# FFN row tiles transposed by DMA instead of TensorE, down weights loaded later, and row statistics moved behind the next batch's masks

**Trace summary.** The page is one execution under the profiler, slowest core; times in us unless marked ns, Lnnn a source line. Parts: engine busy times, 40 slices in busy tenths (PEclk is TensorE's granted clock), DMA queues, the critical chain, the costliest instruction groups (busy, mean ns, idle before and its releaser), DMA issues.

```text
span 1243.6 us, 30611 instructions; the slowest of 8 cores (1236.7 to 1243.6 us)
## 1 busy us (share of the span) xinstructions
PE 1193.2 (96%) x12544; PEld 706.4 (57%) x12544; DVE 458.3 (37%) x915; ACT 671.8 (54%) x764; POOL 281.4 (23%) x392
## 2 busy tenths in 40 slices
PE   3898999999999999999999989999999999999997
PEld 2665776867667586776765544444444444444443
DVE  5964333333433334243257456322212221222122
ACT  5977888898888888989966611111211121112111
POOL 4352222222222223210036687200000000010001
PEclk9999999999999999999999999999999999999999
DMA  9964444445544454530042348621542154215401
GB/s 288 292 209 120 159 143 158 158 139 170 160 135 153 140 184 142 182 124 8 7 115 69 90 139 273 201 98 55 169 153 96 57 170 152 92 61 170 153 30 56
DMA packets 70811, 169.99 MB, mean 137 GB/s; under 512 B 24208, under 2 KB 24464, under 8 KB 70672
## 3 DMA queue, kind: packets, MB, share of 16 engines
q1 hardware_dynamic: 70672, 168.04, 41.8%
HBM read 136.55 MB, written 27.26 MB: 132 GB/s over the span
## 4 chain that ended last, share of the span: by engine, by line
PE 90%; DVE 5%; issue 2%; DMA 2%; ACT 0%; POOL 0%; SPq 0%; DVEq 0%; POOLq 0%; ACTq 0%
PE ps L819 27%; PE ps L630 13%; PE ps L841 12%; PE ps L682 11%; PE ps L712 11%; PE ps L618 9%; PE ps L727 4%; DVE bst_sb L923 2%; DMA xt<-x 2%; PE ps L804 1%; DVE rg L1003 1%; DVE on L1007 0%; PE ps L737 0%; DVE bsr L1015 0%; ACT pt L882 0%
## 5 line engine op out<-in xcount | busy, mean ns | idle before, releaser
L882 ACT ACTIVATE pt<-ps 128x1024 bf16<-128x1024 f32 x576 | 528.8, 974 | 105.2 <-PE ps L682 95.1
L819 PE MATMUL ps<-x2t,gu 128*128 128x512 bf16 x1536 | 335.9, 380 | 0.5 <-DVE x2t L1035 0.5
L819 PEld LDWEIGHTS ps<-x2t,gu 128*128 128x128 bf16 x1536 | 150.0, 98 | 179.9 <-issue 2.6
L901 ACT ACTIVATE sil<-ps 128x512 bf16<-128x512 f32 x96 | 57.3, 597 | 294.2 <-PE ps L819 294.2
L712 PEld LDWEIGHTS ps<-vg,pt 128*128 128x128 bf16 x4352 | 169.1, 98 | 61.3 <-ACT pt L882 16.3
L630 PE MATMUL ps<-xatt,wsl 128*128 128x512 bf16 x768 | 196.4, 385 | 2.6 <-DVE kt L949 1.9
L712 PE MATMUL ps<-vg,pt 128*128 128x65 bf16 x4352 | 185.5, 193 | 11.6 <-DVE on L1007 8.4
L682 PE MATMUL ps<-qt,kt 64*128 64x256 bf16 (+1 forms) x2304 | 170.3, 266 | 1.1 <-ACT pt L882 0.8
L1100 DVE TENSOR_TENSOR hT<-sil,ps 128x512 bf16<-128x512 bf16 x96 | 66.1, 688 | 253.0 <-ACT sil L901 253.0
L841 PE MATMUL ps<-wd,hT 128*128 128x512 bf16 x720 | 156.1, 379 | 0.0
L618 PE MATMUL ps<-wsl,xatt 128*128 128x128 bf16 x2048 | 134.4, 220 | 3.1 <-DVE qt L951 3.1
(11 more groups left out here) (57 smaller groups left out, 647.6 us busy)
## 6 DMA issues: line engine op xcount, KB each, us to landing
gu<-gub SPq DMA_DIRECT2D x96, 512.0 KB, 3.3
xt<-x SPq DMA_DIRECT2D x32, 512.0 KB, 6.9
stage<-wqkv SPq DMA_DIRECT2D x24, 512.0 KB, 4.5
stage<-wgate SPq DMA_DIRECT2D x24, 512.0 KB, 6.0
stage<-wup SPq DMA_DIRECT2D x24, 512.0 KB, 6.3
gub<-wbf SPq DMA_DIRECT2D x48, 256.0 KB, 5.5
stage<-wdown SPq DMA_DIRECT2D x24, 512.0 KB, 5.9
rowbuf<-x SPq DMA_DIRECT2D x16, 512.0 KB, 3.9
```

The lines of the kernel that those rows point to most:

```text
L819: m = t.matmul(ps[:, 2 * (n % 2) + w, :], gu[:, n % 4, w, dc, :], x2t[:, c, dc, :], start=(dc == 0), stop=(dc == DC - 1))
L882: a.activation(out=dst, in_=src, func=AF.Exp, scale=0.125)._wait_ge(qk_ok, tile + 1).then_inc(exp_ok, 1)
L901: a.activation(out=sil[:, n % 2, :], in_=ps[:, 2 * (n % 2), :], func=AF.Silu, scale=DEQ).then_inc(silu_ok, 1)
```

**Old kernel.**

| | before |
|---|---|
| time, median of 3 runs | 1245.91 us (1243.55 to 1246.94) |
| profiled execution: time, span of the slowest core | 1245.24 us, 1243.6 us |
| spans of the 8 cores | 1236.7 to 1243.6 us |
| PE, DVE, ACT, POOL busy | 1193.2, 458.3, 671.8, 281.4 us |
| chain that ended last | PE 90%, DVE 5%, issue 2%, DMA 2% |
| L819 gate and up matmuls, L841 down matmuls on that chain | 27%, 12% |
| DMA moved | 169.99 MB |

**Task.**

```python
x = x + layernorm(attn(layernorm(x)))   # attn: rmsnorm*w, q/k/v, causal softmax, sigmoid gate, @ Wout
x = x + layernorm(ffn(layernorm(x)))    # ffn: silu(x @ wg.T) * (x @ wu.T) @ wd.T
```

**Patch.** Row tiles of `xn2` are brought into `x2t` by DMA transposes on the SyncE queue (`x2_to_cols`), the first four ahead of row loads in the last pair, four between the blocks of the first chunk and eight between those of the second and third. TensorE's transposes and VectorE's copies go. GpSimd forms the rows 8 to 15 in the second and third chunk instead of the first. The four parts of the down weights are loaded at blocks 4, 7, 12 and 16 instead of 4, 6, 8 and 10. In the last pair VectorE takes row statistics one batch after the copy, behind that batch's masks; the last projections before the FFN are spread over seven batches instead of four, and row loads move one slot ahead. Cut to its core:

```diff
@@ -98,7 +98,14 @@
-ROWS_BY_SLOT = ((), (), (), (2, 3), (4, 5), (6, 7, 8, 9), (10, 11, 12, 13), ())
+ROWS_BY_SLOT = ((), (), (2, 3), (4, 5), (6, 7), (8, 9, 10), (11, 12, 13), ())
+X2_AHEAD_OF_ROW = {8: 0, 10: 1, 12: 2, 13: 3}
+
+X2_BY_BLOCK = {(0, 3): 4, (0, 6): 5, (0, 8): 6, (0, 11): 7}
+for _c in (1, 2):
+    for _k in range(4):
+        X2_BY_BLOCK[_c, 8 + 3 * _k] = 4 + 4 * _c + _k
+WD_BY_BLOCK = {4: 0, 7: 1, 12: 2, 16: 3}
 UNITS_BY_SLOT = (1, 1, 2, 2, 3, 3, 3, 0)
@@ -106,13 +113,14 @@
 WO_BY_BATCH = {}
-for _j, _first in enumerate((4, 8, 12, 16, 20, 24, 31)):
+for _j, _batches in enumerate(((4, 4, 5, 5, 6, 6, 7, 7), (8, 8, 9, 9, 10, 10, 11, 11),
+                               (12, 12, 13, 13, 14, 14, 15, 15), (16, 16, 17, 17, 18, 18, 19, 19),
+                               (20, 20, 21, 21, 22, 22, 23, 23), (24, 24, 25, 26, 27, 28, 29, 30),
+                               (31, 31, 32, 32, 33, 33, 34, 34))):
     _parts = [(i, h, p) for i in (2 * _j, 2 * _j + 1) for h in range(2) for p in range(2)]
-    for _k in range(4):
-        WO_BY_BATCH[_first + _k] = _parts[2 * _k:2 * _k + 2]
-X2_BY_BATCH = {28: 0, 29: 1, 30: 2, 35: 3}
-STATS2_BY_BATCH = {16 + k: k for k in range(4)}
-NWO_ATT = 28
+    for _b, _part in zip(_batches, _parts):
+        WO_BY_BATCH.setdefault(_b, []).append(_part)
+STATS2_BY_BATCH = {15 + 2 * k: k for k in range(4)}
...
@@ -304,6 +311,10 @@
             eng.wait_ge(oall_ld[slot % 4], 16 * (slot // 4 + 1))
+        def wait_x2(eng, i):
+
+            eng.wait_ge(x2_ld[i % 4], 16 * (i // 4 + 1))
+
         def own_cols(ap_dc, s0, n):
@@ -411,6 +422,12 @@
                              in_=gub[n % HC]).then_inc(gu_ld[n % 4], 16)
+            def x2_to_cols(i):
+                sp.wait_ge(xn2_ok, i + 1)
+                sp.dma_start_transpose(
+                    x2t[:, i // 4, :, (i % 4) * 128:(i % 4) * 128 + 128],
+                    xn2[:, i % 2, :]).then_inc(x2_ld[i % 4], 16)
+
             nf = len(_ffn)
@@ -425,6 +442,8 @@
                         load_gu(n)
                 for i in ROWS_BY_SLOT[j]:
+                    if i in X2_AHEAD_OF_ROW:
+                        x2_to_cols(X2_AHEAD_OF_ROW[i])
                     sp.wait_ge(x1_ok, i - 1)
@@ -452,10 +471,12 @@
                         sp.wait_ge(gu_ok, n - 3)
                         load_gu(n)
-                    if c == 0 and hc in (4, 6, 8, 10):
-                        if hc == 4:
+                    if (c, hc) in X2_BY_BLOCK:
+                        x2_to_cols(X2_BY_BLOCK[c, hc])
+                    if c == 0 and hc in WD_BY_BLOCK:
+                        k = WD_BY_BLOCK[hc]
+                        if k == 0:
                             sp.wait_ge(wo_ok, 2 * NOWN)
-                        k = (hc - 4) // 2
                         sp.dma_start(out=wd[:, 6 * k:6 * k + 6, :],
@@ -552,7 +573,7 @@
                 chain = row_scales(1, i, chain)
                 if i >= 2:
-                    p.wait_ge(tp2_ok, i - 1)
+                    wait_x2(p, i - 2)
                 p.tensor_scalar(xn2[:, i % 2, :], x1[:, i, :], nmean[:, 1, i:i + 1],
@@ -561,7 +582,7 @@
                 if 5 <= i < 9:
                     chain = normalized(i - 5, chain)
-            for i in range(4, NOWN):
+            for i in range(4, 8):
                 chain = normalized(i, chain)
@@ -582,6 +603,9 @@
                                 ALU.mult).then_inc(rs3_ok, 1)
                 chain += 2
+                if i in (3, 7):
+                    for k in range(i + 5, i + 9):
+                        chain = normalized(k, chain)
@@ -730,14 +754,6 @@
                     m.then_inc(wo_ok, 1)
-            def x2_transposes(i, at):
-                t.wait_ge(xn2_ok, i + 1)
-                bank = ps[:, at, :].bitcast(BF16)
-                for dc in range(DC):
-                    m = t.transpose(bank[:, dc * 128:(dc + 1) * 128],
-                                    xn2[:, i % 2, dc * 128:(dc + 1) * 128], identb[:])
-                m.then_inc(tp2_ok, 1)
-
             for tile in range(NTILE, NTILE + 5):
@@ -762,18 +778,7 @@
                         if h == 0 and i % 2 == 0:
                             wait_slot(t, NSB * (NG - 1) + i // 2)
-                        if unit == 24:
-                            t.wait_ge(x2_ok, 3)
                     out_project(i, h, part, wo_bank(unit))
-                if nb in X2_BY_BATCH:
-                    i = X2_BY_BATCH[nb]
-                    if i == 0:
-                        t.wait_ge(wo_ev, 24)
-                    elif i == 3:
-                        t.wait_ge(wo_ev, NWO_ATT)
-                    else:
-                        t.wait_ge(x2_ok, i)
-                    x2_transposes(i, 7)
                 if b >= 1:
@@ -786,17 +791,9 @@
                     for h in range(2):
                         unit = 2 * (NOWN - 3 + hc) + h
-                        if hc == 2:
-                            t.wait_ge(wo_ev, unit - 1)
-                        elif h == 0:
-                            t.wait_ge(x2_ok, 4)
+                        t.wait_ge(wo_ev, unit - 1)
                         for part in range(2):
                             out_project(NOWN - 3 + hc, h, part, 6 - h)
-                elif 5 <= hc <= 16:
-                    i = hc - 1
-                    if i >= 5:
-                        t.wait_ge(x2_ok, i)
-                    x2_transposes(i, 7)
@@ -808,7 +805,8 @@
             for c in range(4):
-                t.wait_ge(x2_ok, 4 * c + 4)
+                for k in range(4):
+                    wait_x2(t, 4 * c + k)
                 for hc in range(HC):
@@ -824,7 +822,6 @@
                 if c == 0:
                     t.wait_ge(wd_ld, 64)
-                    t.wait_ge(x2_ok, NOWN)
                 for k in range(4):
@@ -1018,23 +1015,17 @@
                 return chain + 1
-            def keep_projected(i, h, bank, chain):
+            def keep_projected(i, h, bank):
                 v.wait_ge(wo_ok, 2 * i + h + 1)
                 v.tensor_copy(x1[:, i, h * 512:(h + 1) * 512], ps[:, bank, :]).then_inc(wo_ev, 1)
-                if h == 0:
-                    return chain
+
+            def first_stats(i, chain):
                 v.wait_ge(wo_ev, 2 * i + 2)
                 v.wait_ge(x1_ok, i + 1)
                 return row_stats(1, i, chain, st2_ok)
-
-            def keep_x2(i, bank):
-                v.wait_ge(tp2_ok, i + 1)
-                v.tensor_copy(x2t[:, i // 4, :, (i % 4) * 128:(i % 4) * 128 + 128],
-                              ps[:, bank, :].bitcast(BF16).rearrange("p (d c) -> p d c", d=DC)
-                              ).then_inc(x2_ok, 1)
@@ -1054,23 +1045,23 @@
                         evacuate(g, n)
                 nb = last_pair_batch(b)
+                for i, h, part in WO_BY_BATCH.get(nb - 1, ()):
+                    if (h, part) == (1, 1):
+                        chain = first_stats(i, chain)
+                if nb in STATS2_BY_BATCH:
+                    chain = second_stats(STATS2_BY_BATCH[nb], chain)
                 for i, h, part in WO_BY_BATCH.get(nb, ()):
                     if part == 1:
-                        chain = keep_projected(i, h, wo_bank(2 * i + h), chain)
-                if nb in STATS2_BY_BATCH:
-                    chain = second_stats(STATS2_BY_BATCH[nb], chain)
-                if nb in X2_BY_BATCH:
-                    keep_x2(X2_BY_BATCH[nb], 7)
+                        keep_projected(i, h, wo_bank(2 * i + h))
             chain = normalize_slot(NG - 1, NSB - 1, chain)
                 if hc in (1, 2):
                     for h in range(2):
-                        chain = keep_projected(NOWN - 3 + hc, h, 6 - h, chain)
+                        keep_projected(NOWN - 3 + hc, h, 6 - h)
+                    chain = first_stats(NOWN - 3 + hc, chain)
                 if 1 <= hc <= 12:
                     chain = second_stats(hc + 3, chain)
-                if 5 <= hc <= 16:
-                    keep_x2(hc - 1, 7)
                 return chain
```

More of the change, by code:

```diff
@@ L215, in build_program @@
         xn2_ok = sem("xn2_ok")
-        tp2_ok = sem("tp2_ok")
-        x2_ok = sem("x2_ok")
+        x2_ld = [sem(f"x2_ld{k}") for k in range(4)]
         pool_chain = sem("pool_chain")
```

**Outcome.** The edit saved 1.4% of the run time.

The kernel with the change takes 1228.63 us against 1245.71 us, a ratio of 0.9864 (95% interval 0.9851 to 0.9878), 17 us less. The forecast was 1233 us, with a range of 1228 to 1242. Times are medians of all executions; ratios leave out those in which a die ran at a lower granted clock and took longer.

The account below looks back on a forecast made before the run. The prediction took TensorE to set the time. Transposes 8.3 us, idle time 3.5 us and clock 1 us sum to 12.8 us, with the DMA price hidden, so 1233 us, range 1228 to 1242.

Parts of the forecast that it names:

- all four terms: 16 rows of transposes, 8.3 us; idle time, 3.5 us; clock, 1 us; DMA transposes that should hide behind early weight loads.
- the term for idle time: End of attention: masks ahead of statistics and spread projections give back 3.5 us of TensorE's 5.5 us idle time.
- Transposes: Twelve rows in the FFN, four in the last pair leave TensorE, about 0.52 us each: 8.3 us.
- a third for the exponentials: Only 3.5 of 5.5 us idle time expected back, since ScalarE's exponentials still set part of these batches.
- The last gap before the FFN: End of attention: VectorE does a row's statistics (1.30 us) before the masks, and the last weighted product waits for those masks.
- The clock: After the long gap the granted clock is 0.94 over the stretch, costing some 1.8 us; 1 us expected back.
- The DMA price: 16 transposes of 256 KB, an estimated 4.6 us of queue time each, once in about three blocks; should hide.
- The strongest way to the other side: Wide transposes delay weight loads, TensorE waits about 2 us at each of 12 in FFN: 1257 us; slower chance 0.07.

**Why the prediction held, and which term was mis-sized.**

The prediction said that TensorE sets the time, that 16 rows of transposes at 0.52 us come off its path (8.3 us), that masks ahead of statistics and spread projections give back 3.5 us of idle time and 1 us of clock, and that the DMA transposes hide. The sum was 12.8 us; 17 us were measured. TensorE did set the time, and all four terms came with their sign; the term for idle time was too small, and one of the waits behind it had another cause than the prediction named.

**Main cause of the outcome.** TensorE, which sets the time, lost 8.4 us of transposes and 6.5 us of idle time. The slowest core's trace gains 16.6 us: 8.7 in the last pair (94.6 to 85.9 us), 7.6 in the first FFN chunk (97.4 to 89.8) and 0.3 ahead of both. Of these, 2.2 + 6.2 = 8.4 us are TensorE's transposes (the 6.2 is what the clock leaves of the chunk's 7.6), 6.5 us are idle time in the last pair (7.9 to 1.4) and 1.4 us is the clock of the first two FFN blocks (8.50 to 7.07 us).

**Transposes: right in size, not separable.** 8.4 us against 8.3. But in these runs the four rows in the last pair count only together with the new order. With the DMA transposes and their load schedule alone, statistics where they were and projections packed, the last pair took 94 us as before, and the kernel gained 0.4% instead of 1.4%. Batches without transposes then waited for exponentials (0.4 to 0.5 us) and for the slot's normalization (2.4 us), and the clock over the last pair was 0.96.

**The idle time: the term that was mis-sized.** 3.5 us were forecast, 6.5 came back. The prediction looked at the 60 us around the FFN's start, where TensorE idled 5.5 us, and there 4.0 came back. It left out the 30 us ahead of them, where TensorE idled another 2.5 us: waits of 0.94 and 1.58 us for a normalization that stood behind statistics on VectorE. With the order changed alone, both were gone. It took off a third for the exponentials, and with the projections spread these cost only 0.7 us.

**The last gap before the FFN: another cause for most of it.** The prediction put the wait for the last masks down to the statistics ahead of them. On the slowest core that wait was 0.68 us before the first mask's products and 2.06 us before the second's. The second mask took 2.56 us instead of 0.41, beside a residual add on GpSimd. At 0.41 us, an estimate, it would have ended at 720.84 us, before TensorE was done with the products ahead of it (720.99 us). So some 2 us of the idle time that came back were not the statistics' own time; the change moved the masks mostly clear of the add (0.70 and 0.41 us in the changed kernel), which the prediction did not foresee.

**The parts do not add.** The sum in the prediction treats them as separate. Alone, the new order gained 0.2% (ratio 0.9978) and the DMA side, transposes and load schedule, 0.4% (0.9960); the two together, with the projections packed, 1.1% (0.9891). With the order alone the FFN waited 1.68 us for VectorE's copy of the last transposed row, which the DMA transpose does away with, and a projection waited 0.8 to 2.9 us for a transfer held up behind row loads, which is gone in every run with the earlier row loads. With the DMA side alone the gaps of VectorE's order remained, and after two of them the clock fell. Each part takes away waits that the other leaves.

**The clock: 1.4 us against 1, and larger where the order is undone.** With statistics ahead of masks, and two of them right ahead of a slot's normalization, the changed kernel took 12 us more, of which an estimated 4 us is a clock of 0.96 over a last pair of 97.2 us. A cleaner undoing, with the second statistics in the batches of the kernel before, took 4 us more. So, once statistics stand ahead of the masks, the batches chosen for the second ones cost twice as much as the order does.

**The DMA price: overestimated, as an estimate.** It was put at 4.6 us of queue time for each wide transpose; the trace shows 1.24 us. The strongest way to the other side, 2 us of waiting at each of twelve transposes, did not come about: over the whole FFN of the changed kernel TensorE waits once for a DMA, 0.28 us on one of eight cores.

**What stays open.** The later down weights and the earlier row loads were in every run with DMA transposes and were not tried alone. Of the row loads the traces show that the last slot's transfer is issued 0.09 us after its normalization with them and 3.6 to 5.0 us after it without; what that is worth in the changed kernel was not measured. Packing the projections again cost 3.4 us by the measured ratios, and the length of the last pair explains 1.3 us of it.

**What to carry to other kernels.**

When an engine off the critical path serves a busy TensorE at fixed points (masks, normalizations), put its deferrable work behind the next such point, and never two deferrable pieces right ahead of a point that the busy engine waits for. Look at what other engines do beside such a point: a short mask can be held up by an add elsewhere. Count the idle time over the whole stage in which the mechanism acts, not only where the gap is largest. Test a change of two parts with each part alone: a small gain of either does not tell what both are worth, and undoing an order means undoing the slots that were chosen for it as well.

**What the runs showed of the hardware.**

**VectorE can be held up by GpSimd's residual add.** Most masks take 0.4 us, one took 2.56 us (minimum, median and maximum in ns of the kernel before):

```profile
L988 DVE TENSOR_TENSOR pt<-pt,masks_sb x128: 370/419/2561, 86.0 to 720.4; 128x512 bf16<-128x512 bf16 x128
```

It is the last one before the FFN (720.43 to 722.99 us), and it ran beside a GpSimd add of two SBUF tensors. The timelines of the kernel before:

```profile
720.14 2.85 DVE L988 TENSOR_TENSOR pt<-pt,masks_sb 128x512 bf16<-128x512 bf16 x2
```

```profile
720.24 2.47 POOL L546 TENSOR_TENSOR x<-x,rowbuf 128x1024 f32<-128x1024 f32 x1 [0.21 <-DVE mvr L1018]
```

Even a product of 128x4 elements is held so. In the run with the DMA transposes and load schedule alone it took 1.79 us, where its median is 0.16 us, and ended when GpSimd's add did (705.46 us); the 2.42 us wait of TensorE follows from it:

```profile
703.12 2.34 POOL L567 TENSOR_TENSOR x<-x,rowbuf 128x1024 f32<-128x1024 f32 x1 [0.21 <-DVE mvr L1015]
...
703.68 1.79 DVE L1000 TENSOR_TENSOR rg<-rg,gates_sb 128x4 f32<-128x4 f32 x1
...
706.26 1.04 PE L736 MATMUL ps<-vg,pt 128*128 128x65 bf16 x16 [2.42 <-DVE on L1004]
```

What it costs TensorE shows in the cores of one run, the changed kernel with statistics ahead of masks again. On four cores the first of the last two masks took 1.47 to 1.55 us beside such an add, and TensorE waited 2.93 to 3.01 us for the masks; on the other four it took 0.39 to 0.47 us, and TensorE waited 1.85 to 1.93. So the collision cost some 1.1 us there; the other 1.85 us and more are waited without it.

The Trainium skill, page "SBUF — State Buffer", section "SBUF: two separate sides", says that a VectorE operation with two SBUF inputs and a GpSimd operation that reads SBUF contend for a shared port pair, which the one that starts first keeps for its whole instruction while the other blocks. The traces agree: the held mask ended at 722.99 us, 0.28 us after GpSimd's add at 722.71 us.

**After short gaps the clock can fall, and the gap's length alone does not decide it.** On the slowest cores TensorE was busy almost throughout, and yet soon after waits of 1.68 to 3.29 us its matmuls ran for a while at the lower of the two levels (1.2 GHz): 8.29 to 9.51 us instead of 7.07 for the first 32 of the FFN (31 of them recorded in one trace), 3.18 instead of 1.83 for eight projections. But other cores show the opposite. In the run with statistics ahead of masks again, waits of 3.29, 2.49 and 1.93 us left the granted clock of core 5 at 1.00 over the last pair and the first FFN chunk. With the projections packed again, all eight cores had the same wait of 0.81 us; on core 2 the clock fell right after it (0.98 over the last pair), on seven it stayed at 1.00.

**A wide DMA transpose costs the queue hardly more than a narrow one.** In the changed kernel the issue of 256 KB took 1.24 us (median), that of 64 KB 1.18 us; the landing took 5.1 us against 2.8 us.
